# Entry of each attention: constants on ScalarE, stacks on two queues, first maxima in two pairs of banks; features without a copy of x

## The diff under test

- Features of a: statistics and the normalization read x itself, in place of a copy of it in h; a wait on the transposes (s_t) guards h before it is written.
- k2's constants (zeros in 64 partitions, ones in one of them) are written by two ScalarE activations that read a broadcast element, in place of two VectorE memsets; the memset of the tile of ones moves ahead of q2's on GpSimd. s_init counts to 2.
- In the windows of body -1, head 0's three stack DMAs of a unit are issued by SyncE and head 1's three by ScalarE, right behind its conversion; SyncE issues for odd units move ahead. In all other bodies SyncE issues the six, as before.
- The eight maxima of group 0 alternate between ps_x and two banks of ps_s, so a pair of matmuls waits for the reduction before the last one.

```diff
--- before.py
+++ after.py
@@ -162,15 +162,14 @@
         def dve_window(dve, t, u):
             if live(t, 2, u, BLOCKS):
                 dve.wait_ge(s_x[u], due(t, 16, 16))
-                dve.tensor_copy(h[:, u, :, :], x[:, bass.ds(t * 2 * BT + u * BT, BT), :]).then_inc(s_h, 1)
-                dve.wait_ge(s_h, due(t, 2 * (BT + 1), (BT + 1) * u + 1))
-                norm.stats(dve, t, u, lambda j: h[:, u, j, :])
+                norm.stats(dve, t, u, lambda j: tile_of(x, t * 2 * BT + u * BT + j))
             if live(t, 2, u - 1, BLOCKS):
                 lo(dve, t, u - 1)
             if live(t, 2, u, BLOCKS):
                 norm.shifts(dve, t, u)
+                dve.wait_ge(s_t, due(t, 2 * EC, EC * (u - 1)))
                 for j in range(BT):
-                    norm.apply(dve, j, h[:, u, j, :], h[:, u, j, :]).then_inc(s_h, 1)
+                    norm.apply(dve, j, h[:, u, j, :], tile_of(x, t * 2 * BT + u * BT + j)).then_inc(s_h, 1)
 
         def lo(dve, t, c):
             for k in range(EC):
@@ -184,7 +183,7 @@
 
         def pe_window(pe, t, u):
             if live(t, 2, u, BLOCKS):
-                pe.wait_ge(s_h, due(t, 2 * (BT + 1), (BT + 1) * (u + 1)))
+                pe.wait_ge(s_h, due(t, 2 * BT, BT * (u + 1)))
                 pe.wait_ge(s_lo, due(t, 2 * EC, EC * (u - 1)))
                 transpose_block(pe, ps[:, u, :, :], h[:, u, :, :], ident, s_t)
 
@@ -565,7 +564,7 @@
         ps_o = psum("ps_o", [P, BLOCK])
 
         feat, s_feat = ahead
-        s_init, s_zero, s_tab = sem("s_init"), sem("s_zero"), sem("s_tab")
+        s_init, s_zero, s_one, s_tab = sem("s_init"), sem("s_zero"), sem("s_one"), sem("s_tab")
         s_wkr, s_wqr, s_wvr, s_wor = sem("s_wkr"), sem("s_wqr"), sem("s_wvr"), sem("s_wor")
         s_wk, s_wq, s_wv = sem("s_wk"), sem("s_wq"), sem("s_wv")
         s_unit, s_nat_h, s_nat_l = sem("s_unit"), sem("s_nat_h"), sem("s_nat_l")
@@ -610,6 +609,14 @@
             return live(t, 1, 1, BODIES) and not (isinstance(t, int) and t == -1)
 
 
+        def first_group(t, c):
+
+            return isinstance(t, int) and 0 <= 32 * t + c < 8
+
+        def max_banks(t, c):
+
+            return ps_s if first_group(t, c) and c % 2 == 1 else ps_x
+
         def maxima(pe, t, c):
 
             g, qi, head = c // 8, (c % 8) // 2, c % 2
@@ -619,16 +626,16 @@
                     for half in range(2):
                         pe.wait_ge(s_stack[1 + half], due(t, 2 * SD, SD * (pair + 1)))
                 pe.wait_ge(s_stack[3 * (g % 2)], due(t, 2 * SD, SD * (pair + 1)))
-            pe.wait_ge(s_red, due(t, 32, c))
+            pe.wait_ge(s_red, due(t, 32, c - 1 if first_group(t, c) else c))
             for half in range(2):
-                mm = pe.matmul(ps_x[:, half, :], q1[:, slot, head, qi * P:(qi + 1) * P],
+                mm = pe.matmul(max_banks(t, c)[:, half, :], q1[:, slot, head, qi * P:(qi + 1) * P],
                                k1[:, pair % 2, head, half * BLOCK:(half + 1) * BLOCK], start=True, stop=True)
             mm.then_inc(s_m, 1)
 
         def scores(pe, t, u, b):
             par, slot = (u // 2) % 2, u % 4
             if isinstance(t, int) and 4 * t + u == 0 and b == 0:
-                pe.wait_ge(s_init, 3)
+                pe.wait_ge(s_init, 2)
             if b == 0:
                 pe.wait_ge(s_shift, due(t, 512, 128 * (u + 1)))
             for i in range(4):
@@ -771,6 +778,28 @@
             src = ps_t[:, 1, :].rearrange("p (a b) -> p a b", b=VW)
             act.activation(v[:, 0, 2 * j:2 * j + 2, :], src[:, :, 0:P], ACT.Copy).then_inc(s_v, 1)
             act.activation(v_next[:, 2 * j:2 * j + 2, :], src[:, :, P:VW], ACT.Copy).then_inc(s_v, 1)
+
+        def entering(t):
+
+            return isinstance(t, int) and t == -1
+
+        def stack(sp, n, heads=(0, 1)):
+
+            pair = n // 4
+            which, half = which_half(n)
+            for head in heads:
+                rows = slice(D * head, D * (head + 1)) if rope is None else slice(head, P, 2)
+                hi, lo = nat_h[rows, n % 2, :].bitcast(F32), nat_l[rows, n % 2, :].bitcast(F32)
+                if which == 0:
+                    cols = slice(half * BLOCK, (half + 1) * BLOCK)
+                    places = ((k1[0:D, pair % 2, head, cols], hi), (k1[D:P, pair % 2, head, cols], lo),
+                              (k2[D:P, pair % 2, head, cols], hi))
+                else:
+                    slot = (2 * pair + half) % 4
+                    places = ((q1[0:D, slot, head, :], hi), (q1[D:P, slot, head, :], hi),
+                              (q2[D:P, slot, head, :], lo))
+                for dst, src in places:
+                    sp.dma_start(dst.bitcast(F32), src).then_inc(s_stack[n % 4], 16)
 
         def act_window(act, t, u, reload=False):
             for b in range(4):
@@ -809,6 +838,9 @@
                 n = converted(u, b)
                 if n is not None and live(t, 8, n, 4 * NPAIR):
                     convert_hi(act, t, n)
+                    if entering(t):
+                        act.wait_ge(s_nat_l, due(t, 8, n + 1))
+                        stack(act, n, (1,))
 
 
         def reduce(dve, t, c):
@@ -816,7 +848,7 @@
             dve.wait_ge(s_m, due(t, 32, c + 1))
             if c % 8 == 0:
                 dve.wait_ge(s_shift, due(t, 512, 128 * (g - 1)))
-            dve.reduce_max(nmax[:, g % 2, head, qi:qi + 1], ps_x[:].rearrange("p a b -> p (a b)"), AX_X,
+            dve.reduce_max(nmax[:, g % 2, head, qi:qi + 1], max_banks(t, c)[:, 0:2, :].rearrange("p a b -> p (a b)"), AX_X,
                            negate=True).then_inc(s_red, 1)
 
         def rotate_odd(dve, t, n):
@@ -912,24 +944,6 @@
 
             return ((t + pair // 2) % (PAIRS // 2)) * 2 + pair % 2
 
-        def stack(sp, n):
-
-            pair = n // 4
-            which, half = which_half(n)
-            for head in range(2):
-                rows = slice(D * head, D * (head + 1)) if rope is None else slice(head, P, 2)
-                hi, lo = nat_h[rows, n % 2, :].bitcast(F32), nat_l[rows, n % 2, :].bitcast(F32)
-                if which == 0:
-                    cols = slice(half * BLOCK, (half + 1) * BLOCK)
-                    places = ((k1[0:D, pair % 2, head, cols], hi), (k1[D:P, pair % 2, head, cols], lo),
-                              (k2[D:P, pair % 2, head, cols], hi))
-                else:
-                    slot = (2 * pair + half) % 4
-                    places = ((q1[0:D, slot, head, :], hi), (q1[D:P, slot, head, :], hi),
-                              (q2[D:P, slot, head, :], lo))
-                for dst, src in places:
-                    sp.dma_start(dst.bitcast(F32), src).then_inc(s_stack[n % 4], 16)
-
         def to_row(sp, g, head):
 
             sp.dma_start(rows[g % 2, head].rearrange("(p a) -> p a", a=BT), rqi[:, head, :]).then_inc(s_row, 16)
@@ -960,7 +974,7 @@
                 to_row(sp, u - 2, 1)
             if live(t, 8, n, 4 * NPAIR):
                 sp.wait_ge(s_nat_l, due(t, 8, n + 1))
-                stack(sp, n)
+                stack(sp, n, (0,) if entering(t) else (0, 1))
             if live(t, 4, u - 2, NGROUP):
                 sp.wait_ge(s_row, due(t, 128, 32 * (u - 1)))
                 spread(sp, u - 2, 0)
@@ -991,16 +1005,19 @@
             if live(t, 4, u - 1, NGROUP):
                 sp.wait_ge(s_rb, due(t, 4, u))
                 sums_to_tile(sp, 0)
-            if u % 2 == 1 and live(t, 8, n, 4 * NPAIR):
+            if entering(t) and live(t, 8, n + 1, 4 * NPAIR):
+                sp.wait_ge(s_nat_l, due(t, 8, n + 2))
+                stack(sp, n + 1, (0,))
+            elif u % 2 == 1 and live(t, 8, n, 4 * NPAIR):
                 sp.wait_ge(s_nat_l, due(t, 8, n + 2))
             if live(t, 4, u - 1, NGROUP):
                 sums_to_tile(sp, 1)
-            if u % 2 == 0 and live(t, 8, n + 1, 4 * NPAIR):
+            if u % 2 == 0 and live(t, 8, n + 1, 4 * NPAIR) and not entering(t):
                 sp.wait_ge(s_nat_l, due(t, 8, n + 2))
                 stack(sp, n + 1)
             if u % 2 == 1 and live(t, 4, u, NGROUP):
                 sp.wait_ge(s_s, due(t, 64, 16 * (u + 1)))
-            if u % 2 == 1 and live(t, 8, n + 1, 4 * NPAIR):
+            if u % 2 == 1 and live(t, 8, n + 1, 4 * NPAIR) and not entering(t):
                 stack(sp, n + 1)
 
         def run(eng, window):
@@ -1026,22 +1043,19 @@
             if rope is not None:
                 sp.dma_start(cos_t[:], rope[0]).then_inc(s_tab, 16)
                 sp.dma_start(sin_t[:], rope[1]).then_inc(s_tab, 16)
-            sp.wait_ge(s_init, 3)
+            sp.wait_ge(s_init, 2)
             run(sp, sp_window)
 
         @block.gpsimd
         def _(pool):
+            pool.memset(ones[:], 1.0).then_inc(s_one, 1)
             pool.memset(q2[0:D, :, :, :].bitcast(F32), 0.0).then_inc(s_init, 1)
             split(pool, 0, wq_r, wq_h[:, 0, :], wq_l[:, 0, :], s_wqr, s_unit, 0, s_wq, 0, 2)
-            pool.memset(ones[:], 1.0).then_inc(s_init, 1)
```

(8 more changed lines are left out.)

## The program it belongs to

```python
x = x + attention_a(layernorm(x))      # 4 x 1024 x 256, 16 heads of 64
x = x + ffn(layernorm(x))              # 256 -> 1024 -> 256, exact gelu
x = x + attention_b(layernorm(x))      # own affine layernorm, down- and up-projections, rotary positions, residual
x = x + ffn(layernorm(x))

def _layernorm(x, axis=-1, eps=1e-05):
    m = jnp.mean(x, axis=axis, keepdims=True)
    v = jnp.var(x, axis=axis, keepdims=True)
    return (x - m) / jnp.sqrt(v + eps)

# attention a
q, k, v = (jnp.einsum('bsm,hmd->bhsd', x, kernel[i]) for i in range(3))
scores = jnp.einsum('bhsd,bhtd->bhst', q, k) * scale
attn = jax.nn.softmax(scores, axis=-1)
out = jnp.einsum('bhst,bhtd->bhsd', attn, v)    # then the output projection
```

## Where the time went without the edit

| what | value |
|---|---|
| median of 3 runs | 3815.72 us (3813.55 to 3816.69) |
| the profiled execution's own time | 3816.01 us |
| its span in the trace | 3814.2 us |
| PE busy | 3607.3 us (95%) |
| DVE busy | 2260.2 us (59%) |
| ACT busy | 1656.7 us (43%) |
| POOL busy | 2625.3 us (69%) |

### Its profile

How to read it: one execution, slowest core, us unless ns; L and a number is a source line. 1 busy time by engine, 2 the same in 40 slices (tenths; PEclk the granted TensorE clock), 3 DMA queues, 4 the chain that set the end, 5 groups by cost and what they waited for, 6 DMA issues and landing times. The chain is left out here.

```text
span 3814.2 us, 61426 instructions
## 1 busy us (share of the span) xinstructions
PE 3607.3 (95%) x17248; PEld 2333.7 (61%) x17248; DVE 2260.2 (59%) x2988; ACT 1656.7 (43%) x3212; POOL 2625.3 (69%) x1467
## 2 busy tenths in 40 slices
PE   3999999999999999997985999999999999999799
PEld 2566666666666666656873555655565556565488
DVE  5444444444444444445756777777777777777354
ACT  1344444444444444444542444444444444444354
POOL 2677778777777777773323777888788778787521
PEclk9999999999999999998996999999999999999899
DMA  6334433343344434411114345444544454444100
GB/s 200 79 81 89 111 79 78 85 111 77 78 89 90 97 80 89 89 40 33 45 56 97 81 85 106 85 85 85 106 85 85 86 105 85 86 87 81 40 18 28
DMA packets 423698, 313.72 MB, mean 82 GB/s; under 512 B 258848, under 2 KB 296608, under 8 KB 422560
## 3 DMA queue, kind: packets, MB, share of 16 engines
q1 hardware_dynamic: 418496, 291.50, 36.5%
q10 hardware_dynamic: 5088, 20.97, 1.5%
HBM read 88.35 MB, written 21.50 MB: 29 GB/s over the span
## 5 line engine op out<-in xcount | busy, mean ns | idle before, releaser
L894 POOL TENSOR_TENSOR a_rs<-a_rs,a_p 128x1024 f32<-128x1024 f32 x384 | 917.0, 2388 | 338.7 <-ACT a_p L802 321.1
L819 DVE TENSOR_REDUCE a_nmax<-a_ps_x 128x1 fp32r<-128x1024 f32 x512 | 627.1, 1225 | 786.0 <-PE a_ps_x L624 782.3
L894 POOL TENSOR_TENSOR b_rs<-b_rs,b_p 128x1024 f32<-128x1024 f32 x384 | 916.7, 2387 | 236.8 <-ACT b_p L802 216.9
L819 DVE TENSOR_REDUCE b_nmax<-b_ps_x 128x1 fp32r<-128x1024 f32 x512 | 626.7, 1224 | 298.7 <-PE b_ps_x L624 294.4
L802 ACT ACTIVATE a_p<-a_ps_s 128x512 f32<-128x512 f32 x1024 | 529.7, 608 | 422.0 <-PE a_ps_s L640 421.7
L802 ACT ACTIVATE b_p<-b_ps_s 128x512 f32<-128x512 f32 x1024 | 529.8, 609 | 342.6 <-PE b_ps_s L640 336.8
L656 PE MATMUL a_ps_o<-a_p,a_v 128*64 128x512 f32 x2048 | 467.7, 598 | 0.0
L656 PE MATMUL b_ps_o<-b_p,b_v 128*64 128x512 f32 x2048 | 467.7, 598 | 0.0
L639 PE MATMUL b_ps_s<-b_q,b_k 128*128 128x512 f32 x1024 | 417.9, 408 | 8.8 <-ACT b_p L802 4.5
L639 PE MATMUL a_ps_s<-a_q,a_k 128*128 128x512 f32 x1024 | 415.9, 406 | 1.1 <-DMA a_q<-a_nmax 1.1
L640 PE MATMUL a_ps_s<-a_q,a_k 128*128 128x512 f32 x1024 | 402.7, 393 | 0.0
(11 more groups left out here) (166 smaller groups left out, 5597.8 us busy)
## 6 DMA issues: line engine op xcount, KB each, us to landing
a_q<-a_nat_h SPq DMA_DIRECT2D x256, 128.0 KB, 2.4
a_k<-a_nat_h SPq DMA_DIRECT2D x256, 128.0 KB, 2.4
b_q<-b_nat_h SPq DMA_DIRECT2D x256, 128.0 KB, 3.4
b_k<-b_nat_h SPq DMA_DIRECT2D x256, 128.0 KB, 3.3
a_q<-a_nat_l SPq DMA_DIRECT2D x128, 128.0 KB, 2.4
a_k<-a_nat_l SPq DMA_DIRECT2D x128, 128.0 KB, 2.4
a_rinv<-rows_a SPq DMA_DIRECT2D x128, 128.0 KB, 3.0
b_q<-b_nat_l SPq DMA_DIRECT2D x128, 128.0 KB, 3.5
```

The costliest lines, as they stand in the source:

```text
L819: dve.reduce_max(nmax[:, g % 2, head, qi:qi + 1], ps_x[:].rearrange("p a b -> p (a b)"), AX_X, negate=True).then_inc(s_red, 1)
L894: pool.tensor_tensor(out, out, p[:, bb, i, :], ALU.add).then_inc(s_sum, 1)
```

## Measured

Change in run time: -0.39%.

| | before | after |
|---|---|---|
| median | 3813.72 us (3810.97 to 3816.69, 6 runs) | 3800.53 us (3795.54 to 3801.34, 6 runs) |
| ratio after to before | | 0.9961, 95% interval 0.9951 to 0.9971 |
| span of the profiled execution | 3814.2 us | 3799.5 us |
| PE / DVE / ACT / POOL busy | 3607.3 / 2260.2 / 1656.7 / 2625.3 us | 3605.6 / 2240.1 / 1671.8 / 2625.3 us |

What follows compares the result with a forecast made beforehand. The change was taken to act only where TensorE waits, in three short stretches, with body loops unchanged: features 3.5, a's entry 7.5 and b's 6.5 us, summed as 17.5 us (0.46%), giving 3799 us, range 3791 to 3810.

Steps and rivals of the forecast that it cites:

- The features: Feature block ahead of attention a: eight blocks each lose a VectorE copy of 0.69 us, giving 3.5 us.
- The stacks on two queues: Each attention's entry: halving stack issues over two queues brings first maxima forward, about 3 us in a, 2 in b.
- a's entry: Attention a up to its first scores: stacks, banks and constants together give 7.5 us.
- The banks: First eight maxima: matmuls and reduction overlap, up to 1.2 us per turn, about 5 us in a, 2 in b.
- The constants: Entry of a: two ScalarE writes of about 4 us, ready when its first conversion is, may cost 0.4 us.
- the memset's end: Entry of b: the first rotation starts at the second VectorE memset's end; that 2.7 us gap goes.
- b's: Attention b up to its first scores: memset gap, stacks and banks together give 6.5 us.
- The strongest way to the other side: Entries: six ScalarE issues of 0.6 us per stack delay projections by the stacks' gain, half-speed clock lasts longer: 3822 us.

## Afterwards

### Why the prediction was right, and which of its terms were not

The prediction was 3799 us, with 3791 to 3810 as its range; the kernel took 3800.53 us, 0.9961 of before. The 3799 us were 17.5 us taken off a median of 3816 us, and the kernel before measured 3813.7 us beside the changed one, so the fair comparison is 17.5 us forecast and 14.9 us measured (11 to 19). The main cause of the gain is the second pair of PSUM banks for the first eight maxima of each attention. Added alone to the kernel before, it gave a ratio of 0.9981 (0.9971 to 0.9990), 7.3 us; taken out of the changed kernel, it left only 0.9986 (0.9976 to 0.9995), so that some 9.5 of the 14.9 us went with it. In two pairs of kernels that have the same stacks and nearly the same idle time of TensorE ahead of the maxima, the stretch from the first maxima to the first scores is 5.3 us (stacks on one queue) and 6.9 us (on two) shorter in attention a with the second pair of banks, and 2.7 and 2.9 us in b.

The words used below: a unit is 512 columns of q or k, rounded by ScalarE (nat_h), subtracted by VectorE (nat_l) and then copied by six "stack" DMAs into the matmuls' operands; the first maxima need three units. An attention's block starts with the issue of its first weight DMA. Each stretch is from one profiled execution.

The terms, point by point, with what the traces measured:

- **The features.** Eight copies of 0.69 us were to give 3.5 us. The two traces with the copy reach attention a at 65.96 and 67.04 us, the four without it at 64.14, 63.60, 63.69 and 64.19: 2.6 us between the means. ScalarE's long wait for a store that shares the DMA engines with a 2 MB load ended at 41.56 and 42.61 us with the copy, and at 40.90, 40.35, 40.43 and 40.93 without it; the remaining blocks then gave 1.2 us (from there to the end 24.4 us with the copy, 23.25 without). The mechanism was right, the size too large by about 1 us. Six of the eight copies start before the end of that wait, and its end moved by 1.4 us between the means, while the two kernels with the copy, whose feature code is the same, end it 1.05 us apart. No kernel changed the features alone.
- **The stacks on two queues, ahead of the first maxima.** This step failed. Three DMAs of each unit moved from SyncE's queue to ScalarE's, and this was to bring about 3 us to the first maxima of a and 2 us to those of b, less what ScalarE's issues delay. Measured from the start of the block, a's came 0.23 us sooner (24.60 us before, 24.37 after), and with the stacks put back on SyncE alone they came at 24.33 us; in b it was 30.20 us with the split and 29.96 us with SyncE alone: nothing in either. Three parts cancel in a. The last stack issue follows the third unit's nat_l by 1.44 us and not by 5.81, 4.4 us won. But that nat_l ends 2.4 us later after the block's start (18.72 us, before 16.31), and the last issue takes 4.21 us to the first maxima, before 2.48, 1.7 us lost. The split between the first two parts varies (the kernel with the banks alone, also on one queue, has its nat_l at 17.82 us), their sum doesn't: the last issue starts 21.9 to 22.1 us after the block in the three kernels with one queue, and 20.2 and 19.9 us in the changed kernel with two pairs and with one pair of banks. So about 2 us were won in issuing, and nearly all of it was lost in landing. Part of nat_l's delay is the order on ScalarE, which issues three DMAs before it keeps v and converts the next unit: with the three issues moved behind the keeping of v, nat_l came 1.0 us earlier and the first maxima as well.
- **The landing.** This is the other part, to which the prediction gave nothing. The DMA view of a's entry gives a median of 2.4 us from issue to landing for each stack DMA before, and 3.2 to 4.4 us after. The lines are, for the copies of nat_h into k, those of before and then those of after:

```profile
a_k<-a_nat_h SPq DMA_DIRECT2D x8, 128.0 KB, 2.4
a_k<-a_nat_h SPq DMA_DIRECT2D x4, 128.0 KB, 3.3
a_k<-a_nat_h ACTq DMA_DIRECT2D x4, 128.0 KB, 3.7
```

  From the third nat_l to the end of the last of these stack issues the DMA engines were already 0.86 busy before the change and moved 187 GB/s; from the third nat_l to the first maxima of the changed kernel they were 0.84 busy and moved 200 GB/s. SyncE's pace of one 128 KB stack DMA per 0.64 us is 205 GB/s, so one queue had been feeding the engines at nearly the rate at which two did. In b it is the same: the last issue follows the third nat_l by 1.45 us and not by 3.09, and takes 5.55 us to the first maxima and not 3.74; from the third nat_l to the first maxima of b the DMA engines' busy share went from 0.75 to 0.87, and what they moved from 145 to 143 GB/s. The Trainium skill has the rule on its page "Trainium Kernel Development and Optimization", Key Constraints: DMAs issued from the SP, ACT and POOL queues run on the same 16 DMA engines, and issuing from several "only saves the sequencer's issue time". The trace agrees: in a about 2 us of issue were saved and 1.7 of them handed back at the landing. That the DMA engines' throughput causes the longer landing is argued from these shares; no kernel with less data was run.
- **The banks.** Up to 1.2 us of each turn of maxima was to go, about 5 us in a and 2 us in b, at the places where matmuls and a reduction used one pair of banks in turn. From the first maxima to the first scores the banks alone gave 5.9 us (23.87 to 18.00) and 2.6 us (26.67 to 24.05): right, and slightly low. Before, matmuls of 1.22 us and a reduction of 1.22 us took turns; after, most reductions follow each other, and VectorE's 12.4 us of work fill three quarters of a stretch of 16.3 us. The prediction had the reduction at 1.32 us, which is TensorE's idle time for it; the slip is 0.1 us. In b VectorE has rotations too (17.6 us busy in 26.7), and less was won there, as forecast.
- **What the split gave later.** This was unforeseen, and in the traces it makes good for much of what the stacks failed to bring, which is luck: with the stacks back on SyncE, a's stretch behind the first maxima takes 18.52 us, with the split 16.31. TensorE had been idle for 4.9 us ahead of it without the split and 1.1 us with it, and its granted clock over the stretch was 0.68 against 0.91 of full speed; the first two matmuls took 1.19 us against 0.69. So some 2.2 us came a stage later, and together with a faster clock; how it divides between the clock and the units' earlier stacks was not taken apart. The whole kernel's time doesn't show it clearly (0.9967 without the split and 0.9961 with it, intervals of 0.9953 to 0.9981 and 0.9951 to 0.9971). In b, where the granted clock behind the first maxima was 0.64 with and without the split, the split gave nothing (24.01 us without it, 24.41 with it).
- **The constants.** In a they were to cost up to 0.4 us; ScalarE's two writes took 3.62 and 3.61 us, ended at 71.4 us, and the first conversion started at 72.1 for the matmuls: no cost. In b the memset's end was to free 2.7 us; measured from the start of the block, the first rotation came 1.5 us sooner (8.47 us before, 6.96 after), because the sine table's DMA then ended last. In the trace of before this DMA is issued at 2010.06 us and lands 4.9 us later, 1.8 us ahead of the first rotation: by that trace no more than this could be won, and the prediction put this wait at nothing.

The sum of the forecast had 3.5 us for the features, 7.5 for a's entry and 6.5 for b's (whose three terms, 2.7, 2 and 2 us, add up to 6.7). The traces give 2.6 us in the features (1.8 between these two alone), 7.8 us in a's entry (48.47 to 40.68 us from block to scores) and 3.6 us in b's (58.21 to 54.61), 14.0 us together. The total held since the banks in both entries, and the split behind the maxima of a, gave more than was asked for, while the features and everything in b ahead of the maxima gave less: errors of both signs, which is luck and no proof of the parts. Most of the banks' gain in a is not clock: in the pair with the stacks on one queue the granted clock of that stretch was 0.65 and 0.68, and the banks gave 5.3 us; in the pair with two queues it was 0.71 and 0.91, and they gave 6.9 us. In b the clock rose in both pairs from 0.50 to 0.64 with the banks, and the two were not taken apart.

That 14.0 us lie so near the measured 14.9 says little by itself. The loops in between were not to change, and the stretch from a's scores to b's block took 1893.8 us before and 1895.0 after (1893.1 to 1894.4 in the other kernels), which gives 1.2 us back. The stretch from b's first scores to the end, which was not to change either, took 1747.7 us before and 1745.0 after, and 1746.0 to 1750.7 in the other kernels. So single traces differ by several us where nothing was changed, and what each part is worth rests on the stretches of the entries and on the medians of the kernels.

The strongest way to the other side, ScalarE's issues delaying the projections by as much as the stacks gain so that the kernel takes 3822 us, is in part what happened ahead of the first maxima of a; but the landing took its share, and together they cancelled that one term and no more. It also counted six issues of a unit for ScalarE, where the change moves three.

### What to carry to other kernels

Where two engines take turns over one buffer at a pipeline's entry (here matmuls 1.22 us, reduction 1.22 us, eight times), look for buffers whose usual user hasn't started yet: banks idle until the first scores were worth 5.3 to 6.9 us in one entry and 2.7 to 2.9 us in the other. Where one queue already issues 128 KB each 0.64 us, and the DMA engines are 0.86 busy in that stretch, a second queue shortened the issuing by 2 us and lengthened the landing by 1.7 us, and issues on a computing engine also delayed what stood behind them in its order. When a wait is removed, read which wait ends next: behind a memset that held a rotation back by 2.7 us stood a table load, and the rotation came only 1.5 us sooner.

### What was not expected of the hardware

ScalarE's three stack issues of a unit took 0.49, 0.85 and 0.63 us, where SyncE's took 0.46, 0.60 and 0.60 us at the same time. One unit stands out: its third issue took 1.50 us on ScalarE and 1.75 us on SyncE in the changed kernel, and 1.82 and 0.77 us with the issues behind the keeping of v. But the kernel before has a like issue in the same unit on SyncE alone (2.03 us), so its cause is open, and the second queue need not be it.

How long TensorE had been idle before the 16 to 24 us from the first maxima to the first scores of a did not fix the granted clock in them. With two pairs of banks it was 0.91 after 1.06 us idle, 0.90 after 2.46, 0.81 after 1.95 and 0.68 after 4.91 us; with one pair it was 0.71 after 0.98 us and 0.65 after 5.13 us. So a short wait went with a high clock with two pairs of banks, and not with one. The lines of two of these stretches, first that of the kernel with the banks alone, then that of the changed kernel with one pair of banks:

```profile
91.50:109.50 18.00, 13.68 (x39) 8.72 (x39) 11.98 (x12) 1.19 (x2) 1.34 (x2) 0.81 0.51 112
87.60:110.80 23.20, 15.21 (x38) 9.75 (x39) 12.22 (x11) 1.86 (x4) 1.36 (x2) 0.71 0.52 110
```

How much of such a stretch the clock alone is worth was not measured by itself.
